# A four-layer graph network on one core: statistics of the head in parts, four buffers for the last places, memsets in five parts, the residual updated unit by unit

## The chip, the core and the metric

The kernel runs on one core of a Trainium2 chip. The core has a tensor engine (PE, whose weight loads are listed apart as PEld), a vector engine (DVE), an activation engine (ACT), a general engine (POOL) and a queue engine (SP) that here only issues DMAs. The metric is the device time of one execution in microseconds (us), lower is better. A kernel is executed several times, and the median is compared.

## What is computed

The reference holds 12,500 nodes with 128 features and 200,000 edges, and applies four graph layers one after the other. Each begins with a layer norm of every node's row, followed by a relu, and adds its result to `x`:

```python
h = jnp.maximum(_layernorm(x, axis=-1), 0.0)
x = x + _L0_gnn_ref(h, edge_weight, bases, w_comp, src, dst, edge_type_8)
h = jnp.maximum(_layernorm(x, axis=-1), 0.0)
x = x + _L1_gnn_ref(h, edge_attr_3, edge_weight, src, dst, 12500, ...)
h = jnp.maximum(_layernorm(x, axis=-1), 0.0)
x = x + _L2_gnn_ref(h, src, dst, edge_attr_128, ...)
h = jnp.maximum(_layernorm(x, axis=-1), 0.0)
x = x + _L3_gnn_ref(h, src, dst, W1, b1, W2, b2)
```

Layer 0 multiplies a node's row by one of eight relation matrices, each a weighted sum of four base matrices, and sums `row[src] * edge_weight` into the destinations. Layer 1 makes the messages with a small network of edge lengths and directions. Layer 2 multiplies the source's projected row by a network of 128 edge values, sums by the *source-sorted* places, and ends in its own layer norm with gamma and beta. Layer 3 is two graph convolutions, `relu(agg @ W + b) + features`, with degrees as norms; its own input is added twice more at its end, which is the residual (`h + features`, `x + ...`) that the change touches.

## The kernel before

The 12,500 nodes lie as 100 blocks of 128 rows; X, the node features, stays in SBUF for the whole run (128 x 100 x 128). Four blocks are a unit, and there are 25 units. Edges come in 196 groups of eight tiles of 128. A0 and A1 are two 128 x 12800 accumulators, which also serve as scratch; WORK is a shared scratch tile cut into named pieces (`hT`, `hrow`, `t0row`, `stat` and so on). PSUM's eight banks are BANK0 to BANK7. The program is written out by hand for each engine in its own order, and engines wait for each other by counting semaphores. No scheduler stands between.

The stages are, in order of time:

- **The head**, until about 274 us. SP loads the inputs. DVE sets up the edge windows (L815 to L831), builds the eight relation matrices `wall` (32 instructions, L844 and L846), makes small constants (L848 to L863) and copies a product of two weights (L865). Then it takes the statistics of all 100 blocks of X (`row_stats`, L886, in order of the four pieces `X_PARTS` in which X is loaded), numbers the edges (L901 to L920), and turns the statistics into the norm (`finish_stats`, L871 to L880, with a square root on ACT, L628). Only then the copying loop runs: ACT makes normed rows of a unit (`h_rows`, L666), PE transposes them (`turn`, L1501), DVE copies the transposed unit out of PSUM (`turned_rows`, L931), and PE multiplies each block by the eight relation matrices (`relations`, L1511 and L1512, two products of 128 x 512). ACT copies one half of the result (L674) and DVE the other (`half_rows0`, L937) into one of two `t0row` slots, and SP stores the slot to the table in HBM (L386).
- **Passes 0, 1, 3 and 4**: POOL gathers table rows for each group of edges by indirect DMAs (L607, 32 an iteration into a ring of four groups), PE sums them into windows by selection matrices, and DVE adds the windows to A0 (and A1).
- **Pass 2**: the messages of layer 2 are scattered into 384-row cells in HBM (L560) and later read back a unit of five blocks at a time (`load_cells`, L480), matched and summed (`matches` L1289, `cell_sums` L1702, `add_cells` L1299 and L1300). The last side of the cells is read after the last scatter, in 20 units (`last_units`), with two buffers `cellb`. DVE also takes each unit's statistics there (L886).
- **Boundaries between the passes**: ACT stages the accumulator, PE projects it (`project`), DVE adds it to X and takes statistics (`sums`), `finish_stats` makes the norm, and DVE writes table rows, which SP stores. Meanwhile POOL sets A0 to zero for the next pass: once before the first pass (L541), once after pass 0 and once after pass 3 (L618, both after all 25 units are staged), and once after pass 2 (L591, after the last cells are added). DVE waits for the zeros (`s_zero0`) at the start of the next pass.
- **The layer-3 tables**: `rows3` (L1444) scales the rows of layer 3's input by the degrees, unit by unit. After pass 3, `conv_rows` makes the second table (L1458, L1461, L1465), and one instruction of 128 x 12800 (L1480) adds twice the input to X, before pass 4.

## Time and profile before

| What | us |
|---|---|
| Median of 3 runs | 10805.07 |
| Lowest and highest | 10802.54, 10807.81 |
| The profiled execution | 10808.91 |
| Its span in the trace | 10806.8 |

The page of the profile lists the busy time of each engine, the span in 40 slices, the chain of work that ended last, and the costliest groups of instructions. POOL is busy for 70% of the span, PE for 66%, DVE for 43% and ACT for 14%. A timeline row reads: start in us, duration in us, engine, line, operation, output <- input, shape, count, and in brackets the idle time of that engine just before, with what ended it. A queue engine is written SPq. A share of the chain says how much of the span an engine or line held up, not how busy it was.

### The profile page before, as it was taken

The page shows a single profiled execution, that of the slowest core. Times are in us where ns is not written, and L with a number is a line of the kernel's source. Part 1 is how long each engine was busy: PE and PEld are TensorE (multiplying, and loading weights), DVE is VectorE, ACT ScalarE, POOL GpSimd, SP SyncE. Part 2 cuts the span into 40 slices and gives each one's busy share as a digit, 9 for nine tenths or more (in the row PEclk, how much of TensorE's full clock was granted, in tenths as well). Part 3 has the DMA queues.
Part 4 walks back from the last instruction along what each step waited for, and adds up shares of the span by engine and source line. Part 5 has one row for each costly group of instructions (what it writes and reads, how often), then busy time and mean ns, then how long its engine had stood idle before and what let it go on. Part 6 is the DMA issues. An engine that isn't in the chain of part 4 may idle for free.

```text
span 10806.8 us, 143341 instructions
## 1 busy us (share of the span) xinstructions
PE 7178.3 (66%) x40894; PEld 5878.5 (54%) x40894; DVE 4692.7 (43%) x10809; ACT 1524.4 (14%) x2652; POOL 7568.5 (70%) x7880
## 2 busy tenths in 40 slices
PE   6788888878888888778888883444444443333334
PEld 3455555557777777667777772444444433333333
DVE  5555555566666666545555556333333331110112
ACT  3111111121111111422222222000000010000001
POOL 0777777757777777477777770777777757777775
PEclk9666666678988898889999996555555555555555
DMA  6222222223333333346666653222222222222222
GB/s 242 64 62 62 61 62 62 61 69 78 76 77 78 78 75 80 98 154 192 191 192 189 193 185 101 53 53 53 53 53 53 53 60 53 53 53 53 53 53 66
DMA packets 663456, 971.43 MB, mean 90 GB/s; under 512 B 275916, under 2 KB 470796, under 8 KB 663150
## 3 DMA queue, kind: packets, MB, share of 16 engines
q0 software_dynamic: 251008, 515.91, 17.5%
q1 hardware_dynamic: 412224, 453.38, 14.6%
q10 hardware_dynamic: 144, 1.32, 0.0%
q8 instruction: 21, 0.34, 0.0%
q14 instruction: 59, 0.48, 0.0%
HBM read 729.64 MB, written 240.34 MB: 90 GB/s over the span
## 4 chain that ended last, share of the span: by engine, by line
POOL 52%; issue 21%; PE 14%; DMA 6%; DVE 5%; DVEq 1%; POOLq 1%; ACT 1%; ACTq 0%; SPq 0%
POOL WORK L607 47%; POOL cells L560 5%; PE BANK L1557 3%; PE BANK L1702 3%; DMA WORK<-tab,IDX 2%; PE BANK L1690 2%; PE BANK L1680 2%; DMA cells<-WORK,IDX 1%; PE BANK L1672 1%; PE BANK L1511 1%; PE BANK L1512 1%; DMA tab<-WORK 1%; PE BANK L1526 1%; DMA A<-cells 1%; DVE A L1247 0%
## 5 line engine op out<-in xcount | busy, mean ns | idle before, releaser
L607 POOL DMA_INDIRECT WORK<-tab,IDX x6272 | 5950.8, 949 | 2273.5 <-issue 2185.6
L1557 PE MATMUL BANK<-WORK 128*128 128x80 f32 x9408 | 2067.9, 410 | 2487.3 <-DMA WORK<-tab,IDX 2487.1
L1557 PEld LDWEIGHTS BANK<-WORK 128*128 128x128 f32 x9408 | 1955.7, 316 | 2719.6 <-issue 2228.0
L560 POOL DMA_INDIRECT cells<-WORK,IDX x1568 | 1544.8, 985 | 502.7 <-issue 459.5
L997 DVE TENSOR_TENSOR A<-A,BANK 128x80 f32 x784 | 185.7, 237 | 2682.1 <-PE BANK L1557 2573.9
L1631 PEld LDWEIGHTS BANK<-WORK 128*128 128x128 f32 x6272 | 840.1, 210 | 449.8 <-DVE WORK L1183 287.5
L1631 PE MATMUL BANK<-WORK 128*128 128x80 f32 x6272 | 839.0, 292 | 224.6 <-DVE WORK L1183 224.1
L1610 PE MATMUL BANK<-B2S,ONES 128*128 128x128 bf16 x3136 | 711.3, 227 | 0.0
L979 DVE TENSOR_TENSOR WORK<-BANK,DREL 128x640 f32<-128x640 f32 x784 | 636.5, 817 | 47.5 <-DVE BANK L1201 23.7
L1690 PE MATMUL BANK<-A 80*128 80x128 f32 x3136 | 475.5, 298 | 267.4 <-DVE A L1247 267.4
L1680 PEld LDWEIGHTS BANK<-R,A 128*128 128x128 f32 x3136 | 527.1, 199 | 225.3 <-issue 208.5
L1619 PE MATMUL BANK<-R,WORK 128*128 128x128 f32 x3136 | 617.1, 321 | 0.0
L1690 PEld LDWEIGHTS BANK<-A 80*128 80x128 f32 x3136 | 413.4, 205 | 294.1 <-issue 290.2
L1526 PE MATMUL BANK<-WORK,ONES 128*128 128x500 bf16 (+4 forms) x2156 | 565.6, 440 | 0.0
L1680 PE MATMUL BANK<-R,A 128*128 128x128 f32 x3136 | 563.7, 303 | 0.0
L1619 PEld LDWEIGHTS BANK<-R,WORK 128*128 128x128 f32 x3136 | 522.5, 209 | 22.3 <-issue 1.1
L1334 DVE TENSOR_TENSOR WORK<-A,BANK 128x512 f32<-128x512 f32 x392 | 268.4, 685 | 549.0 <-ACT A L752 523.9
L1171 DVE TENSOR_TENSOR WORK<-WORK,BANK 128x384 f32<-128x384 f32 x392 | 215.8, 550 | 564.4 <-DMA WORK<-tab,IDX 559.9
L1672 PE MATMUL BANK<-A,CW 128*128 128x512 f32 x784 | 437.2, 641 | 21.9 <-DMA A<-tab 21.9
L1526 PEld LDWEIGHTS BANK<-WORK,ONES 128*128 128x128 bf16 x2156 | 289.6, 140 | 289.2 <-issue 234.8
L747 ACT ACTIVATE A<-BANK,R 128x512 f32<-128x512 f32 x392 | 269.3, 687 | 1221.7 <-PE BANK L1672 1221.7
L1082 DVE TENSOR_TENSOR WORK<-BANK,WORK 128x1024 bf16<-128x1024 f32 (+1 forms) x392 | 415.5, 1102 | 21.2 <-issue 20.6
(221 smaller groups left out, 8815.6 us busy)
## 6 DMA issues: line engine op xcount, KB each, us to landing
A<-cells SPq DMA_DIRECT2D x140, 975.0 KB, 5.8
WORK<-tab,IDX POOLq DMA_INDIRECT x6272, 2.5
A<-in_rbf SPq DMA_DIRECT2D x196, 512.0 KB
tab<-WORK SPq DMA_DIRECT2D x100, 512.0 KB, 2.6
cells<-WORK SPq DMA_DIRECT2D x50, 780.0 KB, 6.2
A<-drow_d SPq DMA_DIRECT2D x196, 160.0 KB
tab<-WORK SPq DMA_DIRECT2D x100, 256.0 KB, 2.3
cells<-WORK,IDX POOLq DMA_INDIRECT x1568
```

The lines of the kernel that those rows point to most:

```text
L560: pool.indirect_dma_start(cells, bass.IndirectOffsetOnAxis(IDX[:, j // 2, c:c + 1], 0), ring2[:, j, t, :], None).then_inc(rows_out[j], 16)
L607: pool.indirect_dma_start(ring[:, j, t, :], None, tabs[p], bass.IndirectOffsetOnAxis(IDX[:, j // 2, c:c + 1], 0))\
L979: eq = v.tensor_tensor(at, iota_p[:, 0:W].unsqueeze(1).to_broadcast([P, GT, W]), group_tiles(DREL, i, j).unsqueeze(2).to_broadcast([P, GT, ...
L1082: last = v.tensor_tensor(oh[:, :, at:at + wide], iota_p[:, 0:wide].unsqueeze(1).to_broadcast([P, GT, wide]), group_tiles(dst_bits[:, k], i ...
L1526: return mm(bank[:, NB * (lo - at):NB * (hi - at)], ONES[:, :], blocks[:, t, :].unsqueeze(1).to_broadcast([P, hi - lo, NB]), start=start, ...
L1557: last = mm(BANK[4 + j % 2][:, 0:W], ring[:, j, t, :], sel[:, j % 2, t, :], start=(t == 0), stop=(t == GT - 1))
L1610: return mm(to, ONES[:, :], B2S[:, k, :], start=False, stop=True)
L1619: mm(to, h2[:, 128 * t:128 * t + 128], res("w2p")[:, 128 * s:128 * s + 128], start=True, stop=False)
L1631: last = mm(BANK[4 + j % 2][:, P * a:P * a + W], msg1[:, s, t, 128 * a:128 * a + 128], sel[:, j % 2, 4 * s + t, :], start=(s == 0 and t == ...
L1672: mm(BANK[s][:, :], CW[:, :], rbf_t[:, j % 2, 512 * s:512 * s + 512], start=True, stop=True).then_inc(c_mm, 1)
L1680: mm(to, hs2[:, s, 128 * t:128 * t + 128], res("w2t"), start=True, stop=False)
L1690: last = mm(BANK[4 + s][:, 128 * t:128 * t + 128], pick[0:W, j % 2, 128 * (4 * s + t):128 * (4 * s + t + 1)], twin[0:W, j % 2, :], start=T ...
```

## The change

The change has five places.

1. **The head.** DVE now builds `wall` first, copies the product (L865 before), takes the statistics of the first six units alone, finishes their norm, and enters the copying loop. The other 19 units' statistics are taken inside it, one unit after each of the first three block copies of a unit; their norm is finished in three parts after units 2, 4 and 6. The edge windows are set up after unit 8 (`window_setup`), the constants after unit 10, the edge numbers after unit 12, and the source blocks after unit 14. The loop of DVE and ACT is written out for 25 units. SP loads the early weights and the first piece of X ahead of `dst`, and issues the stores of `drow_d` and `idx0` after 36 pairs of table stores. Some small tiles move to another piece of WORK.
2. **The last places.** `cellb` has four buffers, two of them in the piece of A0 that held the radial inputs; in `last_units` a load waits for the unit four before it.
3. **Memsets.** The three of A0 that follow a pass are issued in five parts of 128 x 2560 each. Those after pass 0 and pass 3 follow the staging of five units each; that after pass 2 follows the normed rows of layer 3 (units 1, 5, 9, 13 and 17).
4. **The residual.** `rows3` adds twice the input to X for each unit, after it has written the unit's table row; the large instruction after `conv_rows(4)` is gone.

The diff, cut to its core (`...` marks what is left out):

```diff
+STATS_AFTER = (2, 4, 6)
...
-        cellb = A0[:, 7424:7424 + 2 * UC * 3 * ROWW].rearrange("p (s c w) -> p s c w", s=2, c=3 * UC)
+        cellb = [A0[:, at:at + UC * 3 * ROWW].rearrange("p (c w) -> p c w", c=3 * UC)
+                 for at in (7424, 7424 + UC * 3 * ROWW, 0, UC * 3 * ROWW)]
...
-            return UNITS2 // 2 * (SPANS * q + h - 1)
+            return UNITS2 // 2 * (SPANS - 1) * q + UNITS2 // 4 * q + UNITS2 // 2 * (h - 1)
...
-            sp.dma_start(dst_i, dst).then_inc(s_dst, 16)
             sp.dma_start(work(EARLY_FROM, EARLY_N), early).then_inc(s_early, 16)
             for c, (lo, hi) in enumerate(X_PARTS):
+                if c == 1:
+                    sp.dma_start(dst_i, dst).then_inc(s_dst, 16)
                 sp.dma_start(X[:, lo:hi, :], x[lo:hi].rearrange("b p f -> p b f")).then_inc(s_x[c], 16)
...
-            with sp.Fori(0, NB // 2) as i:
+            def store_pair(i):
                 for s in range(2):
                     sp.wait_ge(row0_a, 2 * i + s + 3)
                     sp.wait_ge(row0_v, 2 * i + s + 3)
                     sp.dma_start(tab0_v[ds(2 * i + s, 1)].rearrange("b p f -> (b p) f"), t0row[:, s])\
                       .then_inc(row_out[s], 16)
+            with sp.Fori(0, 36) as i:
+                store_pair(i)
+            sp.wait_ge(s_rows16, 1)
+            sp.dma_start(drow_d.rearrange("(p g) n -> p (g n)", g=2), dstl_s).then_inc(s_rows_out, 16)
+            sp.wait_ge(s_idxc, 1)
+            sp.dma_start(idx0.rearrange("i p t -> p i t"), idx_i.rearrange("p (i t) -> p i t", t=IT)).then_inc(s_idx0, 16)
+            with sp.Fori(0, NB // 2 - 36) as i:
+                store_pair(i + 36)
...
+            def load_cells(side, u, done, cu, k, slots=2):
                 sp.wait_ge(part_done, done)
                 apart(sp)
-                sp.wait_ge(cell_mm, 2 * cu + 2)
-                sp.dma_start(cellb[:, k].rearrange("p (s c) w -> p s (c w)", s=UC),
+                sp.wait_ge(cell_mm, 2 * (cu - slots) + 6)
+                sp.dma_start(cellb[k].rearrange("p (s c) w -> p s (c w)", s=UC),
...
+                last = units_done(q, SPANS)
+                for k in range(4):
+                    load_cells(0, k, (SPANS + 1) * (q + 1), last + k, k, 2 if k < 2 else 4)
+                with sp.Fori(0, UNITS2 // 4 - 1) as i:
+                    for k in range(4):
+                        load_cells(0, 4 * i + k + 4, (SPANS + 1) * (q + 1), last + 4 * i + k + 4, k, 4)
...
-                    pool.memset(A0[:, :], 0.0).then_inc(s_zero0[3], 1)
+                    for c in range(5):
+                        pool.wait_ge(normed, UNITS + 4 * c + 1)
+                        pool.memset(A0[:, c * NP // 5:(c + 1) * NP // 5], 0.0).then_inc(s_zero0[3], 1)
...
-                    pool.wait_ge(staged, 2 + units_before(p + 2, STAGED))
-                    pool.memset(A0[:, :], 0.0).then_inc(s_zero0[p + 1], 1)
+                    for c in range(5):
+                        pool.wait_ge(staged, 2 + units_before(p + 1, STAGED) + UNITS // 5 * (c + 1))
+                        pool.memset(A0[:, c * NP // 5:(c + 1) * NP // 5], 0.0).then_inc(s_zero0[p + 1], 1)
...
+            root(0, 0)
+            for u in range(UNITS + 2):
+                for c, (lo, hi) in enumerate(X_PARTS):
+                    if UB * u == lo:
+                        act.wait_ge(s_norm, norms(0, c))
+                if u < UNITS:
+                    h_rows(0, u, u % 2)
+                if u >= 2:
+                    half_rows0(u - 2, u % 2)
+                    if u - 2 in STATS_AFTER:
+                        root(0, STATS_AFTER.index(u - 2) + 1)
...
+            def finish_stats(which, part=None):
+                lo, hi = (0, NB) if part is None else X_PARTS[part]
                 cells_too = UNITS2 * nq if which == 3 else UNITS2 * nq + UNITS if which > 3 else UNITS
...
+                v.wait_ge(stats, hi // UB if which == 0 else UNITS * min(which, 3) + cells_too)
+                here = slice(lo, hi)
+                step(v.tensor_tensor(mean[:, here], stat[:, here, 1], stat[:, here, 4], ALU.add))
+                step(v.tensor_tensor(dif[:, here], stat[:, here, 1], stat[:, here, 4], ALU.subtract))
...
+            def x_stats(u):
+                for c, (lo, hi) in enumerate(X_PARTS):
+                    if UB * u == lo:
+                        v.wait_ge(s_x[c], 16)
+                row_stats(lambda b: x_block(UB * u + b), UB * u)
...
+            first_units = X_PARTS[0][1] // UB
+            for u in range(first_units):
+                x_stats(u)
+            finish_stats(0, 0)
+            turned_rows(0, 0, 0)
+            for u in range(UNITS):
+                if u + 1 < UNITS:
+                    turned_rows(0, u + 1, (u + 1) % 2)
                 for b in range(UB):
-                    v.wait_ge(made0, UB * u + b + UB + 2)
-                    v.wait_ge(row_out[b % 2], stored(0, 0) + 16 * (UB // 2 * u + b // 2))
-                    v.tensor_copy(t0row[:, b % 2, 512:1024], BANK[5 + 2 * (b % 2)][:, :]).then_inc(row0_v, 1)
-            ahead(v, 1, lambda u, s: turned_rows(0, u, s), half_rows0)
+                    half_rows0(u, b)
+                    later = first_units + 3 * u + b
+                    if b < 3 and later < UNITS:
+                        x_stats(later)
+                if u in STATS_AFTER:
+                    finish_stats(0, STATS_AFTER.index(u) + 1)
+                if u == 8:
+                    window_setup()
+                if u == 10:
+                    constants()
+                if u == 12:
+                    edge_numbers()
...
+                loads = [pairs_done(q, SPANS)] * 2 + [UNITS2 // 4 * q] * 2
                 def unit(u, i, k, more):
+                    after, turns = (k + 1) % 4, i + (k + 1) // 4
                     add_cells(u, cu + u, 0, 6)
                     if more:
-                        matches(cu + u + 1, loads + i + k + 1, 1 - k, 0)
+                        matches(cu + u + 1, loads[after] + turns + 1, after, 0)
                     add_cells(u, cu + u, 1, 5)
...
+                some = X[:, ds(UB * u, UB), :]
+                v.scalar_tensor_tensor(out=some, in0=A1r[:, ds(UB * u, UB), :], scalar=2.0, in1=some,
+                                       op0=ALU.mult, op1=ALU.add).then_inc(affine, 1)
...
-            step(v.scalar_tensor_tensor(out=X[:, :, :], in0=A1r, scalar=2.0, in1=X[:, :, :], op0=ALU.mult, op1=ALU.add))
             plain_pass(4)
+            v.wait_ge(affine, 2 * UNITS)
             each_unit(v, conv_rows(5, "gb2"))
```

Two places show the order of the instructions. On DVE in the head, from the copy of the product on (L865 before), the statistics of all blocks followed, and at the end of the edge numbers the norm of all 100 blocks ahead of the first transposed unit (L931):

```order
L917 CAST A<-A 128x1568
L918 TENSOR_SCALAR A<-IOB,R 128x128
L919 MEMSET A 128x5
L920 MEMSET A 64x1
L871 TENSOR_TENSOR WORK<-WORK 128x100
L872 TENSOR_TENSOR WORK<-WORK 128x100
L873 TENSOR_TENSOR WORK<-WORK 128x100
L874 TENSOR_TENSOR WORK<-WORK 128x100
L875 TENSOR_SCALAR WORK<-WORK 128x100
L876 SCALAR_TENSOR_TENSOR WORK<-WORK 128x100
L879 RECIPROCAL WORK<-WORK 128x100
L880 SCALAR_TENSOR_TENSOR WORK<-WORK 128x100
```

In the changed kernel the same engine goes from the copy of the product (L852 there) by 24 statistics and a norm of 24 blocks to the first two transposed units (L963) and the first block copy (L968):

```order
L852 COPY CW<-BANK 128x128
L875 BN_STATS WORK<-X 128x6 x24
L860 TENSOR_TENSOR WORK<-WORK 128x24
L861 TENSOR_TENSOR WORK<-WORK 128x24
L862 TENSOR_TENSOR WORK<-WORK 128x24
L863 TENSOR_TENSOR WORK<-WORK 128x24
L864 TENSOR_SCALAR WORK<-WORK 128x24
L865 SCALAR_TENSOR_TENSOR WORK<-WORK 128x24
L868 RECIPROCAL WORK<-WORK 128x24
L869 SCALAR_TENSOR_TENSOR WORK<-WORK 128x24
L963 COPY WORK<-BANK 128x512 x2
L968 COPY WORK<-BANK 128x512
```

What stood ahead of the loop (edge windows, constants, 76 statistics, edge numbers) now stands between its copies. After unit 12, for example, DVE copies a transposed unit, four halves, and then numbers the edges (L933, L934, L938):

```order
L963 COPY WORK<-BANK 128x512
L968 COPY WORK<-BANK 128x512 x4
L933 TENSOR_REDUCE A<-A 98x2
L934 TENSOR_TENSOR A<-A 98x2048
L938 SCALAR_TENSOR_TENSOR A<-A 128x1568
L963 COPY WORK<-BANK 128x512
```

The second place is DVE at the table of layer 3 (`rows3`) and just ahead of pass 4. Before, the body for one unit ended with its table row (L1444), and ahead of pass 4 stood the one large addition to X (L1480), here with the last rows of `conv_rows` and the copy that opens the pass (L1062):

```order
L1458 TENSOR_TENSOR WORK<-WORK,R 128x512
L1461 SCALAR_TENSOR_TENSOR WORK<-WORK,A 128x512
L1465 TENSOR_TENSOR WORK<-WORK,DEG 128x512
L1480 SCALAR_TENSOR_TENSOR X<-A,X 128x12800
L1062 CAST BANK<-IOB 128x128
```

Now `rows3` has a second instruction for each unit (L1503 there), here its loop and its last unit:

```order
L1499 TENSOR_TENSOR WORK<-A,DEG 128x512
L1503 REGISTER_ALU
L1503 SCALAR_TENSOR_TENSOR X<-A,X 128x512
L330 REGISTER_ALU
L330 COMPARE_AND_BRANCH
L1499 TENSOR_TENSOR WORK<-A,DEG 128x512
L1503 SCALAR_TENSOR_TENSOR X<-A,X 128x512
L1116 CAST BANK<-IOB 128x128
```

The work on X has moved from ahead of pass 4 to the stretch ahead of pass 3, in 25 pieces.

## Rows read from the trace of the kernel before

**Rows 1.** Page, part 4: shares of the chain that ended last, by engine.

```profile
POOL 52%; issue 21%; PE 14%; DMA 6%; DVE 5%; DVEq 1%; POOLq 1%; ACT 1%; ACTq 0%; SPq 0%
```

**Rows 2.** Timeline of DVE, head: start us, us, engine line operation, [idle before <-releaser].

```profile
8.53 0.98 DVE L815 CAST DREL<-A 128x1568 f32<-128x1568 int32 x1 [8.40 <-DMA A<-in_dst]
...
19.60 0.29 DVE L844 TENSOR_SCALAR WORK<-WORK 128x128 f32<-128x128 f32 x1 [1.03 <-issue]
...
31.48 0.23 DVE L848 CAST IOB<-WORK 128x128 bf16<-128x128 f32 x1
...
37.97 0.29 DVE L865 COPY CW<-BANK 128x128 f32<-128x128 f32 x1
...
38.30 0.87 DVE L886 BATCH_NORM_STATS2 WORK<-X  x4
...
69.14 2.27 DVE L901 TENSOR_REDUCE A<-A 98x2 f32<-98x2048 int32 x1
...
77.92 0.33 DVE L871 TENSOR_TENSOR WORK<-WORK 128x100 f32<-128x100 f32 x1
...
82.42 0.26 DVE L880 SCALAR_TENSOR_TENSOR WORK<-WORK 128x100 f32<-128x100 f32 x1
...
93.50 0.69 DVE L937 COPY WORK<-BANK 128x512 f32<-128x512 f32 x1 [1.25 <-DMA tab<-WORK]
```

**Rows 3.** Windows 30 to 40 us: busy of each engine, PEclk, DMA share, GB/s.

```profile
30.00:40.00 10.00, 0.00 (x0) 0.00 (x0) 8.77 (x33) 0.00 (x0) 0.00 (x0) 1.00 1.08 212
```

**Rows 4.** Timeline of SP in the head, the last input load.

```profile
39.43 0.43 SPq L375 DMA_DIRECT2D A<-in_eweight  x1
```

**Rows 5.** DMA issues, 0 to 50 us: count, KB each, us to landing.

```profile
A<-in_eweight SPq DMA_DIRECT2D x1, 784.0 KB, 5.9
```

**Rows 6.** DMA issues, 60 to 300 us.

```profile
tab<-WORK SPq DMA_DIRECT2D x100, 512.0 KB, 2.6
...
idx<-A SPq DMA_DIRECT2D x1, 784.0 KB, 6.1
```

**Rows 7.** Chain of waits, 85 to 110 us, in order of time.

```profile
96.25 0.86 PE BANK L1512 x2
```

**Rows 8.** Timeline of PE in the last places, its first two units.

```profile
6498.58 4.17 PE L1702 MATMUL BANK<-A 128*128 128x129 f32 x18 [37.53 <-DVE A L1289]
...
6504.86 2.28 PE L1702 MATMUL BANK<-A 128*128 128x129 f32 x18 [0.77 <-DVE A L1289]
```

**Rows 9.** Timeline of DVE in the last places: the first half's addition, three units.

```profile
6513.18 0.56 DVE L1299 TENSOR_TENSOR A<-A,BANK 128x384 f32 x1 [0.26 <-PE BANK L1702]
...
6517.63 0.56 DVE L1299 TENSOR_TENSOR A<-A,BANK 128x384 f32 x1 [0.26 <-PE BANK L1702]
...
6609.81 0.55 DVE L1299 TENSOR_TENSOR A<-A,BANK 128x384 f32<-128x384 f32 x1
```

**Rows 10.** Windows 6503 to 6513 us, columns as in rows 3.

```profile
6503.00:6513.00 10.00, 6.97 (x60) 6.58 (x60) 8.25 (x22) 0.00 (x0) 0.00 (x0) 1.00 0.62 201
```

**Rows 11.** Timeline of POOL after pass 0.

```profile
2294.48 10.77 POOL L618 MEMSET A<- 128x12800 f32 x1 [14.35 <-ACT WORK L640]
```

**Rows 12.** Timeline of DVE after pass 0, in finish_stats.

```profile
2301.00 4.32 DVE L875 TENSOR_SCALAR WORK<-WORK 128x100 f32<-128x100 f32 x1
```

**Rows 13.** Timeline of DVE after pass 2.

```profile
6612.66 9.97 DVE L1117 TENSOR_SCALAR DEG<-DEG 128x100 f32<-128x100 f32 x1
...
6624.27 0.21 DVE L875 TENSOR_SCALAR WORK<-WORK 128x100 f32<-128x100 f32 x1
```

**Rows 14.** Timeline of DVE in rows3.

```profile
6733.29 1.47 DVE L1444 TENSOR_TENSOR WORK<-A,DEG 128x512 f32 x2 [2.15 <-DMA tab<-WORK]
```

**Rows 15.** Timeline of POOL ahead of pass 4.

```profile
8771.52 10.76 POOL L618 MEMSET A<- 128x12800 f32 x1 [68.43 <-ACT WORK L640]
...
8782.52 10.54 POOL L607 DMA_INDIRECT WORK<-tab,IDX  x1 [0.23 <-issue]
```

**Rows 16.** Timeline of DVE ahead of pass 4.

```profile
8778.75 13.48 DVE L1480 SCALAR_TENSOR_TENSOR X<-A,X 128x12800 f32<-128x12800 f32 x1
```

217 lines of the change are left out of this document (104 added, 113 removed).

## The prediction

> **What bounds the kernel now.** I read the shares of the chain first. POOL holds 52% of it [rows 1], nearly all by the gathers of the four gather passes, which the change does not touch. I then read the stretches between the passes on the timelines, engine by engine, because only there does the change move work. The reader is to see in them which wait ends last. In the head it is DVE's serial preparation until 82.4 us, and after it the two products of PE for each block, 0.86 us each with no gap [rows 2, 7]. In the last places DVE and PE wait for a load every second unit [rows 9]. After passes 0 and 2 DVE stands in `finish_stats` or ahead of it until POOL's memset is over [rows 11 to 13]. Ahead of pass 4 POOL's first gather takes 10.54 us [rows 15], while DVE runs one instruction of 13.48 us [rows 16]. Five terms follow. They lie one after the other in time and every stage starts from the end of the last, so they add.
>
> **Memset after pass 0: 4.1 us less.** The single-source instruction L875 takes 4.32 us [rows 12] and ends at 2305.3, just when the memset begun at 2294.48 ends (10.77 us) [rows 11]. Elsewhere it takes 0.21 [rows 13]. In five parts of about 2.15 us (10.77 / 5), each after five staged units, the last begins at about 2294.5, where the whole one begins now, and ends at 2296.7, 4.3 us ahead of L875. The saving is 4.32 - 0.21 = 4.1. The parts run beside additions into X and statistics. I take this as free, since a two-source instruction is not held by a memset: the one of 13.48 us began inside POOL's (8771.52 + 10.76 = 8782.3) and still ran at 12800 / 13.48 = 950 elements per us [rows 15, 16], and these have two sources too or read one row for statistics. If the parts hold DVE after all, the 4.1 is lost.
>
> **Memset after pass 2: 9.7 us less.** Two small instructions, one of them L1117, wait side by side 9.97 us for the memset [rows 13]. Without it they need about 0.2 each, together less than 0.3 more than one. 9.97 - 0.3 = 9.7. The memset moves beside `rows3`, whose instructions have two sources in SBUF, the kind of rows 16, so again I take nothing for it. Its last part follows unit 17 of 25, so it ends ahead of the next pass.
>
> **Residual: 10.1 us less ahead of pass 4.** The first gather takes 10.54 instead of some 0.94, and ends 0.8 us after the 13.48 us instruction (8793.06 against 8792.23) [rows 15, 16]. I read that DVE holds back POOL's making of descriptors. Without the instruction the gather saves 9.6 us. It began at 8782.52, 0.23 after the end of the memset, which now ends earlier. The last table store, issued near 8779 and 2.6 us to landing by the median of rows 6, lets it start at about 8782.0: 0.5 more. Bounds: 9 and 10.7. What is added in `rows3` is 25 instructions of 128 x 512, 0.7 us each as the two table rows of the same size (1.47 / 2), 17 us in all. DVE writes two rows in 1.47 and is idle 2.15 us for their stores in each pair of units [rows 14]. Two additions of 0.7 fit into 2.15 us, since the row is written and its store issued ahead of the addition. The last addition lies beside the last store. I take 0; were it not hidden at all it would be 17 us, which the 2.15 us of idle time in each pair rule out, so the bound I keep is 2.
>
> The Trainium skill (SBUF — State Buffer, § Who interferes with whom) says that a probe saw `tensor_tensor` with two SBUF sources not hold back a DMA issued by GpSimd, as making descriptors needs the write interface. By that rule something else held the first gather and this term is 0. The trace here speaks against the rule: the gather's end follows the instruction's end by 0.8 us.
>
> **Last places: 20 us less.** The same addition begins at 6513.18 in the third unit and at 6609.81 in the twentieth [rows 9]: 96.6 / 17 = 5.68 us per unit. A unit that finds its cells loaded takes 6517.63 - 6513.18 = 4.45 us, of which DVE's and PE's work leave next to nothing idle. With four buffers the load is issued three units (13 us) ahead. The DMA share is 0.62 at 201 GB/s [rows 10], that is about 320 GB/s at a share of 1; 975 KB per unit in 4.45 us is 224 GB/s, so bandwidth suffices. 19 cycles x 1.23 = 23.4. Against it stands that PE works some halves at the lower clock: its 18 matmuls took 4.17 us at first and 2.28 after (granted clock 1.00 in that window) [rows 8, 10]. The 5.68 includes such halves and the 4.45 none, and I cannot say that they all go. I take 20, bounds 13 and 23.5.
>
> **Head: 16.7 us less.** Until now the third block's copy, the first that needs a freed slot, stands at 93.50 [rows 2]. DVE's new way there is `wall` (31.48 - 19.60 = 11.9), the copy of the product, six units of statistics (0.87 each plus little, 5.5), one norm (77.92 to 82.68, 4.8), and about 7 us for the first unit through ACT, PE and the copies. Begun at 10 us, where the weights arrive latest, this makes 40. But the loads decide: DMA is full there (share 1.08 in 30 to 40 us) [rows 3], the last input is issued at 39.43 and lands 5.9 later, at 45.3 [rows 4, 5], and the first table store stands behind it in the same queue. It lands at about 47, the third copy follows at 47.3. Start: 93.5 - 47.3 = 46.2 us earlier.
>
> From it goes what now stands between the copies. DVE's idle time ahead of a copy is 1.25 us [rows 2], so a step of D costs D - 1.2, at best D - 2.3 if PE's second pair of banks absorbs more, at worst D.
> - Edge windows: from 8.53 to 19.60 - 1.03 = 18.57, D = 10.0, costs 8.8.
> - Constants: 37.97 - 31.48 = 6.5, costs 5.3.
> - Edge numbers and source blocks: 77.92 - 69.14 = 8.8 in two steps, costs 6.4.
> - Three norms: 24 to 28 columns for 100 and no table load; half of the 4.8, so 2.4 each, costs 3.6.
> - Nineteen statistics of 0.87 in idle times of 1.25: 0.
> - PE falls idle for some 8 us once and restarts at the lower clock: 4.17 - 2.28 = 1.9 [rows 8].
> - The store of `idx0`, 6.1 us to landing against 2.6 for a table store [rows 6], stands between table stores: 3.5.
>
> Sum 29.5, so 46.2 - 29.5 = 16.7. With the best slack and no restart it is about 25, with the worst about 3. I take 16.7 by the idle time of the row.
>
> The Trainium skill (TensorE: Matmul & The Clock Gate, § Part 1) has the idle array fall to half rate until activity releases it. That would charge 1.9 us for each of the three long steps, not only for the longest: 3.8 more, and 12.9 for the head. The rows show the restart once, at the start of the last places; no row here shows one in the copying loop.
>
> **The sum.** 4.1 + 9.7 + 10.1 + 20 + 16.7 = 60.6 us. The profiled execution took 10808.9 us and would take 10748.3. It stands 3.8 us above the median of the runs, so I forecast a median of 10744.
>
> **The rivals.**
> - The head gives nothing. Every step costs its full D (10.0 + 6.5 + 8.8 + 7.2 = 32.5), PE restarts cold after all seven steps (13.3) and `idx0` costs 6.1: 51.9 against 46.2, so 5.7 us slower. For it speaks that PE is the bound there with no gap [rows 7], so lost PE time is not won back; against it, DVE's idle time before each copy and the second pair of banks. The total is 43.9 - 5.7 = 38.2: 10767.
> - The last places are bound otherwise: slow halves on PE stay, or the loads come one after the other at about 5 us each. Then 13: 10751. Against it speaks the second unit of each pair, which ran in 4.45 us.
> - The large addition was not what held the gather. Then 10.1 falls away: 10754. Against it speaks the 0.8 us between the two ends.
> - The other side, slower: after the step of 10 us in the copying loop PE stays at its lower clock for the rest of the head. A block of two products then takes 3.44 instead of 1.72, 1.7 us more. The 64 blocks after unit 8 would cost 110 us: 10744 + 110 = 10854. The change turns slower by a measurable amount from about 82 / 1.7 = 48 blocks at the lower clock. For it: the clock does fall after a wait [rows 8]. Against it: there it was back within one half unit, and PE is busy without gaps here.
> - The change doesn't do what it says, as when a wait keeps the loads of the third and fourth buffer back or a memset part still overlaps DVE's single-source instructions. Without the last places and the two memset terms, 26.8 remain: 10778.
>
> **How the numbers follow.** I give my forecast 0.62, the head without gain 0.14, the last places bound otherwise 0.10, the gather 0.07, the slower case 0.03 and the change without its effects 0.04. The range should hold eight in ten. All best ends together are 4.1 + 9.8 + 10.7 + 23.5 + 25 = 73 (10732), all worst ends 0 + 9 + 7 + 13 + 3 = 32 (10773). As several durations that I add lie in stretches not yet seen in this order, I go from 10724 to 10774, which leaves out the last two cases. A measurement of this kernel can tell 0.2% from no change, 21.6 us, so faster means under 10783. All cases but the slower one lie there: faster 0.95, same 0.02, slower 0.03.
>
> **What would show it.** Right: first gather of pass 0 some 17 us earlier; third block copy near 47; a gap of about 9 us in the products after unit 8; the last places' units near 4.5 us with no wait for a load; L875 after pass 0 and L1117's counterpart near 0.2; the first gather of pass 4 near 1 us. `rows3` keeps its 3.6 us per pair. Wrong: gaps in the loop beyond the steps, a third copy after 50, units of 5 us or more, or a first gather that is again ten times as long as the next. The forecast fails as a whole if one of the long passes changes its length, since 10 us per group over 784 groups outweighs all that is counted here.

## The result, and the profile after

The changed kernel takes 10758.34 us (median of 5 runs, 10755.5 to 10759.71) against 10805.09 for the kernel before (five runs here, three in the table before): 0.9954 of its time, 95% interval 0.9942 to 0.9965. That is 46.7 us less. Forecast were 60.6 less and a time of 10744; the range of 10724 to 10774 holds it. The profiled execution took 10759.48 us, its span 10757.6 us, 49.2 less than before. The page's shares of the chain hardly move (before: [rows 1]):

```profile
POOL 50%; issue 20%; PE 16%; DMA 7%; DVE 4%; DVEq 1%; SPq 1%; POOLq 1%; ACT 1%; ACTq 0%
```

So the page alone tells little. The landmarks on the timelines tell more: the same event in both traces, and how much earlier it now comes.

| event | before | after | earlier by | forecast up to here |
|---|---|---|---|---|
| head over (first iota cast) | 274.05 | 267.42 | 6.6 | 16.7 |
| first gather after pass 0 | 2359.98 | 2348.64 | 11.3 | 20.8 |
| first scatter (pass 2) | 4466.45 | 4455.69 | 10.8 | 20.8 |
| last scatter | 6488.16 | 6483.62 | 4.5 | 20.8 |
| last unit's addition | 6609.81 | 6580.52 | 29.3 | 40.8 |
| statistics after pass 2 begin | 6622.86 | 6583.85 | 39.0 | 50.5 |
| first gather of pass 3 | 6746.02 | 6705.43 | 40.6 | 50.5 |
| second gather of pass 4 | 8793.36 | 8743.55 | 49.8 | 60.6 |

Differences between the lines give most terms, measured for forecast: head 6.6 for 16.7, scatter pass 6.2 longer for 0, last places 24 for 20 (29.3 less the 5.3 by which their first match comes earlier), memset after pass 2 9.7 for 9.7, `rows3` 1.6 for 0. Two are read at the instructions themselves, as their lines hold other work too: memset after pass 0 4.1 for 4.1 (the norm there takes 3.42 us instead of 7.55) and first gather of pass 4 9.6 for 10.1. Far off are two terms, the head and the scatter pass.

The head on VectorE (columns: start us, us, engine, line and operation, in brackets the idle time before it and its releaser; L968 is `half_rows0`'s copy, L963 the copy of a unit's transposes):

```profile
36.64 0.69 DVE L968 COPY WORK<-BANK 128x512 f32<-128x512 f32 x1 [2.72 <-PE BANK L1569]
...
47.95 0.69 DVE L968 COPY WORK<-BANK 128x512 f32<-128x512 f32 x1 [7.75 <-DMA tab<-WORK]
...
114.23 0.97 DVE L891 CAST DREL<-A 128x1568 f32<-128x1568 int32 x1
...
124.80 1.28 DVE L968 COPY WORK<-BANK 128x512 f32<-128x512 f32 x2
129.42 0.69 DVE L968 COPY WORK<-BANK 128x512 f32<-128x512 f32 x1 [3.34 <-PE BANK L1569]
...
139.27 0.22 DVE L912 CAST IOB<-WORK 128x128 bf16<-128x128 f32 x1
...
146.35 1.28 DVE L968 COPY WORK<-BANK 128x512 f32<-128x512 f32 x2
150.96 0.69 DVE L968 COPY WORK<-BANK 128x512 f32<-128x512 f32 x1 [3.34 <-PE BANK L1569]
...
210.08 0.69 DVE L968 COPY WORK<-BANK 128x512 f32<-128x512 f32 x1 [1.06 <-DMA tab<-WORK]
217.34 0.69 DVE L968 COPY WORK<-BANK 128x512 f32<-128x512 f32 x1 [6.57 <-DMA tab<-WORK]
```

Four kinds of hole show: 7.75 us ahead of the third block's copy, the long steps themselves (from 114.23, from 139.27), the wait for PE behind each of them (3.34, ordinarily about 1), and 6.57 at the two index stores. Why PE is late behind a step stands in its own timeline after the windows' step:

```profile
125.63 2.04 PE L1568 MATMUL BANK<-WORK 128*128 128x512 f32 x2 [8.36 <-DVE WORK L968]
127.47 1.91 PE L1569 MATMUL BANK<-WORK 128*128 128x512 f32 x2
129.18 1.13 PE L1568 MATMUL BANK<-WORK 128*128 128x512 f32 x2
130.14 1.02 PE L1569 MATMUL BANK<-WORK 128*128 128x512 f32 x2
```

It was idle for 8.36 us, and its next halves follow each other after 1.84, 1.71 and 0.96 us instead of 0.86. From 125.63 to 131.00, where the four end, are 5.37 us instead of 3.44: 1.9 us for this restart. Behind the constants' step and behind the index stores the same rows of PE are

```profile
147.17 2.05 PE L1568 MATMUL BANK<-WORK 128*128 128x512 f32 x2 [4.83 <-DVE WORK L968]
149.01 1.92 PE L1569 MATMUL BANK<-WORK 128*128 128x512 f32 x2
150.72 1.91 PE L1568 MATMUL BANK<-WORK 128*128 128x512 f32 x2
152.43 1.45 PE L1569 MATMUL BANK<-WORK 128*128 128x512 f32 x2
...
218.18 2.04 PE L1568 MATMUL BANK<-WORK 128*128 128x512 f32 x2 [4.87 <-DVE WORK L968]
220.01 1.79 PE L1569 MATMUL BANK<-WORK 128*128 128x512 f32 x2
```

Counted the same way, as time between starts beyond 0.86 us a half, the loop's five restarts take 2.8 (gap at the start), 1.9 (windows), 3.1 (constants), 1.8 (edge numbers) and 1.7 us (index stores), after idle times of 6.22, 8.36, 4.83, 4.70 and 4.87 us. The windows show the granted clock of these stretches (columns: stretch, PE, PE's weight loads, DVE, ACT and POOL busy, PEclk, DMA share, GB/s):

```profile
100.00:110.00 10.00, 9.17 (x25) 4.10 (x24) 4.95 (x9) 6.14 (x14) 0.00 (x0) 1.00 0.62 253
...
120.00:130.00 10.00, 4.37 (x6) 1.99 (x7) 5.92 (x13) 0.58 (x1) 0.37 (x1) 0.66 0.26 105
...
140.00:150.00 10.00, 5.17 (x10) 2.07 (x9) 7.00 (x21) 1.86 (x5) 0.00 (x0) 0.82 0.33 134
150.00:160.00 10.00, 10.00 (x24) 4.46 (x23) 3.72 (x6) 4.29 (x9) 0.00 (x0) 0.84 0.49 200
...
170.00:180.00 10.00, 10.00 (x23) 4.43 (x23) 3.57 (x6) 3.92 (x8) 0.00 (x0) 0.83 0.59 243
...
210.00:220.00 10.00, 5.13 (x13) 2.21 (x12) 2.67 (x4) 2.67 (x6) 3.95 (x1) 0.91 1.06 239
```

The clock is below full behind each of the three long steps (windows, constants, edge numbers), and again behind the index stores.

The other places came as forecast. On VectorE and on GpSimd:

```profile
2293.79 0.21 DVE L864 TENSOR_SCALAR WORK<-WORK 128x100 f32<-128x100 f32 x1
...
6506.41 0.55 DVE L1353 TENSOR_TENSOR A<-A,BANK 128x384 f32 x1 [0.26 <-PE BANK L1760]
...
6510.79 0.55 DVE L1353 TENSOR_TENSOR A<-A,BANK 128x384 f32 x1 [0.26 <-PE BANK L1760]
...
6580.52 0.55 DVE L1353 TENSOR_TENSOR A<-A,BANK 128x384 f32<-128x384 f32 x1
...
6583.36 0.19 DVE L1171 TENSOR_SCALAR DEG<-DEG 128x100 f32<-128x100 f32 x1
```

```profile
8731.31 2.23 POOL L636 MEMSET A<- 128x2560 f32 x1 [9.63 <-ACT WORK L659]
8742.30 0.95 POOL L624 DMA_INDIRECT WORK<-tab,IDX  x1 [8.76 <-DMA IDX<-in_src]
8743.55 0.94 POOL L624 DMA_INDIRECT WORK<-tab,IDX  x1 [0.30 <-issue]
```

The instruction of 4.32 us [rows 12] takes 0.21, that of 9.97 [rows 13] 0.19. A unit of the last places takes 6510.79 - 6506.41 = 4.38 us and none waits for a load ([rows 9] had 5.68 on average). The first gather takes 0.95 us for 10.54 [rows 15].

### The profile page after: what moved, and what is told of

The parts are those of the page before. It is cut to its first block, busy times and chain, and to the rows that moved or that the text cites. A ratio compares the mean times of both kernels' runs of the same rounds, so it can differ in the third digit from the quotient of the medians.

```text
span 10757.6 us, 142660 instructions
## 1 busy us (share of the span) xinstructions
PE 7193.9 (67%) x40894; PEld 5875.8 (55%) x40894; DVE 4669.2 (43%) x10857; ACT 1524.9 (14%) x2655; POOL 7569.4 (70%) x7892
## 4 chain that ended last, share of the span: by engine, by line
POOL 50%; issue 20%; PE 16%; DMA 7%; DVE 4%; DVEq 1%; SPq 1%; POOLq 1%; ACT 1%; ACTq 0%
POOL WORK L624 45%; PE BANK L1615 6%; POOL cells L575 5%; DMA WORK<-tab,IDX 4%; PE BANK L1760 3%; PE BANK L1748 2%; PE BANK L1738 2%; DMA tab<-WORK 1%; PE BANK L1730 1%; DMA cells<-WORK,IDX 1%; PE BANK L1584 0%; DVE A L1301 0%; PE BANK L1568 0%; PE BANK L1668 0%; POOLq L611 0%
## 5 line engine op out<-in xcount | busy, mean ns | idle before, releaser
L1033 DVE TENSOR_TENSOR WORK<-BANK,DREL 128x640 f32<-128x640 f32 x784 | 635.5, 816 | 55.7 <-issue 26.3
```

The source lines that it names most:

```text
L1033: eq = v.tensor_tensor(at, iota_p[:, 0:W].unsqueeze(1).to_broadcast([P, GT, W]), group_tiles(DREL, i, j).unsqueeze(2).to_broadcast([P, GT, ...
```

## The experiments

### The four parts apart

Each part alone, put into the kernel before. Runs of the kernel before beside them: 31, median 10809.99.

```diff
 e1: the head's part of the diff alone
 e2: the last places' part alone (cellb in four, cell_in in four, load_cells and last_units;
     the four semaphores of the window set-up are two there, in the same order of waits)
+    for c in range(5):                                                   # e3: the three memsets alone
+        pool.wait_ge(staged, 2 + units_before(p + 1, STAGED) + UNITS // 5 * (c + 1))
+        pool.memset(A0[:, c * NP // 5:(c + 1) * NP // 5], 0.0).then_inc(s_zero0[p + 1], 1)
+    v.scalar_tensor_tensor(out=some, in0=A1r[:, ds(UB * u, UB), :], ...)  # e4: the residual alone
```

> The kernel before with only the head part of the change (statistics in four parts between the product copies, windows, constants and edge numbers after units 8 to 14, the two index stores after 36 pairs). Theory A (the head's gain in the changed kernel is all it gives, and it is carried through unchanged): 6 to 8 us off, the first iota copy at 267.4, ratio 0.9994. Rival B (the forecast's size, 16.7 us, was right and something of the other parts took it back): the head ends near 257 and the time falls by 16 to 17 us, ratio 0.9985. Third, for the scatter pass: if the head causes its extra 6.2 us, first to last scatter takes 2028 here and the time does not change (ratio 1.0000); if not, 2022.

> The kernel before with only the four buffers for the last places (four semaphores of the window set-up are two here, so that there are enough; their order is as before). Theory A (the last places were held by their two buffers and gain what the changed kernel shows): 24 us off, units of 4.4 us instead of 6.3, ratio 0.9978. Rival B (the gain there comes in part from the other parts, or is given back by transfers of the next pass): 13 to 20 us, ratio 0.9981 to 0.9988. If this part causes the scatter pass's extra 6.2 us, first to last scatter takes 2028 and the gain is 18; if not, 2022.

> The kernel before with only the memsets of the accumulator in five parts, each waiting for the fifth of the staging or of the norm that frees it. Theory A: 4.1 us after pass 0 and 9.7 us after pass 2, none elsewhere, 13.8 off, ratio 0.9987. Rival B (the parts of 2.23 us on GpSimd slow VectorE beside them through the shared memory port, so half is given back): 7 us, ratio 0.9994. Rival C (the stores of the rows after pass 2 stop standing back to back only through the parts, 1.6 more): 15.4 off. Scatter pass: 2028 if this part causes its extra, else 2022.

> The kernel before with only the residual added unit by unit in the row pass after pass 2 instead of in one instruction of 13.48 us before pass 4. Theory A (the large instruction held the first gather of pass 4, 10.54 us, which then takes 1 us): 9.6 us off, and 1.6 more if the row pass's stores come apart through the added work, 9.6 to 11.2, ratio 0.9990. Rival B (an addition with two sources in SBUF does not hold GpSimd's descriptor writing, so the gather is long for another reason): 0 to 1 us off, the first gather still takes 10 us. Rival C (the added 25 additions lengthen the row pass by their own time, 0.6 us each): 5 slower there, 5 off in all.

| run | median | ratio, 95% interval |
|---|---|---|
| head | 10798.32 | 0.9991 (0.9982 to 1.0001) |
| last places | 10788.53 | 0.9981 (0.9972 to 0.9991) |
| memsets | 10797.37 | 0.9989 (0.9979 to 0.9998) |
| residual | 10800.45 | 0.9991 (0.9981 to 1.0000) |

The four ratios multiplied give 0.9952, the whole change has 0.9954: the parts add. Single ratios are too coarse for the terms (the kernel before alone ran from 10797 to 10821, and the intervals of head and residual reach 1), so I read the terms in the profiles. Stages in us, from landmark to landmark; the last places go from their first match to the instruction behind their last statistics (L1117 before, L1171 in the changed kernel):

| profile | head over at | then to first gather after pass 0 | second pass | scatter pass | last places | first gather of pass 4 |
|---|---|---|---|---|---|---|
| before | 274.05 | 2085.9 | 2106.5 | 2021.7 | 115.5 | 10.54 |
| before, again | 274.58 | 2082.7 | 2106.8 | 2023.0 | 116.2 | 10.48 |
| head alone | 267.65 | 2082.7 | 2105.8 | 2022.1 | 117.0 | 10.55 |
| last places alone | 274.80 | 2080.8 | 2108.4 | 2025.3 | 92.0 | 10.54 |
| memsets alone | 274.82 | 2082.7 | 2108.9 | 2021.7 | 120.8 | 10.48 |
| residual alone | 275.28 | 2083.5 | 2106.7 | 2022.8 | 121.2 | 0.95 |
| all but last places | 266.73 | 2083.4 | 2109.5 | 2025.9 | 116.2 | 0.95 |
| changed | 267.42 | 2081.2 | 2107.1 | 2027.9 | 91.6 | 0.95 |
| changed, again | 267.83 | 2082.1 | 2109.3 | 2026.1 | 91.5 | 0.95 |

The head is over at 266.7 to 267.8 in the four kernels that have its part as it is in the change, and at 274.1 to 275.3 in the five without, so rival B of the head's run (an end near 257) is out. The scatter pass of 2028 us comes with none of the parts alone; the last places' part has 2025.3. The last places are the best seen term: 91.5 to 92.0 with four buffers, 115.5 to 121.2 with two, which are also the less steady. The memsets' kernel gives the 4.1 us after pass 0, as there the statistics take 3.42 instead of 7.55; after pass 2 the instruction of 9.97 takes 0.20. Neither the copies beside the parts (last addition of pass 0 to first statistic of `finish_stats`: 39.62 us against 39.61 before) nor `rows3` became longer, so rival B of that run, parts that slow VectorE beside them, is out.

The residual's kernel keeps the memset in one piece and has only the large addition gone; the memsets' kernel keeps the addition and has the memset far away. Their GpSimd rows, of the residual's first:

```profile
8775.41 10.77 POOL L618 MEMSET A<- 128x12800 f32 x1 [68.41 <-ACT WORK L640]
8786.42 0.95 POOL L607 DMA_INDIRECT WORK<-tab,IDX  x1 [0.25 <-issue]
```

```profile
8767.11 2.23 POOL L621 MEMSET A<- 128x2560 f32 x1 [9.64 <-ACT WORK L643]
8778.17 10.48 POOL L609 DMA_INDIRECT WORK<-tab,IDX  x1 [8.83 <-DMA IDX<-in_src]
```

So the long gather goes with the addition and not with the memset. The Trainium skill (SBUF — State Buffer, § Who interferes with whom) has a `tensor_tensor` with both sources in SBUF not hold back descriptors made by GpSimd. The addition here is a `scalar_tensor_tensor` with two such sources, and its first gather takes 10.54 and 10.48 us with it and 0.95 without it, so the rule is not to be carried over to it. The second of these fences also shows why the 0.5 us of an earlier start did not come: the gather waits for its indices, not for the memset.

`rows3` with the first gather behind it takes 47.1, 47.0 and 47.1 us in before, its repeat and the memsets' kernel, and 45.2 to 45.5 in the head's, the last places', the residual's and the changed kernel (from the first row of `rows3` to the first gather of pass 3). As parts that do not touch it have the short form too, its 1.6 us belong to no part.

### Both kernels once more, and the change without the last places

```diff
 e8: the changed kernel, with before's cellb, cell_in, load_cells and last_units
 e11: the kernel before, unchanged      e12: the changed kernel, unchanged
```

> The changed kernel with the last places as in the kernel before (two buffers), everything else changed. Two questions. Scatter pass, first to last scatter: theory A (its 2028 and 2025 us in the two kernels with four buffers against 2021.7 to 2022.8 in the four without belong to the four buffers): 2022 here. Theory B (variation between executions): anything from 2021 to 2028. Last places: with two buffers their length should be between 115.5 and 121.2 as in the four runs without; the whole is 24 to 29 us minus the scatter pass's 3 to 6 slower than the changed kernel, 10778 to 10785.

> The kernel before once more, for a second profile. Of the stages after the head nothing was changed: theory A (their length varies between executions): the second pass (first gather to first scatter, 2105.8 to 2111.3 in ten profiles) and the scatter pass (2021.7 to 2029.0) together differ from this kernel's first profile (4128.2) by more than 3 us, and the last places from 115.5 by more than 2. Rival B (the scatter pass depends on the kernel): 2021.7 within 1, last places 115.5 within 1.

> The changed kernel once more, for a second profile. Scatter pass, first to last scatter: theory A (varies between executions of one kernel): differs from its first profile's 2027.9 by more than 2, as low as 2023. Theory B (the kernels with four buffers have it longer by their code): 2025 to 2029, since six profiles with four buffers average 2026 and the two of the kernel before read 2021.7 and 2023.0. The head should end within 1 us of 267.4 and the last places within 1 us of 91.6 in either.

Without the last places' part the median is 10779.51, 0.9970 of the kernel before beside it (0.9960 to 0.9981) where the changed kernel has 0.9954. That is 17 us by the ratios and 21 by the medians, which come from different sets of runs. The last places take 116.2 us there, within the 115.5 to 121.2 expected. The other question was the scatter pass. With two buffers six profiles give 2021.7, 2022.1, 2021.7, 2022.8, 2023.0 and 2025.9, mean 2022.9; with four, eight profiles give 2027.9, 2025.3, 2024.9, 2026.8, 2029.0, 2023.2, 2025.8 and 2026.1, mean 2026.1. One kernel read twice differs by 1.3 (before) and 1.9 (changed). Both repeats moved less than the theory of variation asked for. In the kernel before, second pass and scatter pass together moved by 1.7 us and the last places by 0.7, where more than 3 and more than 2 were expected. In the changed kernel the scatter pass moved by 1.9, where more than 2 was expected. The rival, that the pass depends on the kernel, missed in the kernel before too (it allowed 1 us) and held in the changed one (2025 to 2029). The means stand 3.2 apart, the ranges overlap, and the run without the four buffers lies with those that have them. The two new buffers are not touched in that pass. So the cause of the 6.2 us stays open: neither the buffers nor variation between executions is shown to make so much. Differences of this size stand between kernels in other stages too, which no part touches: from the head's end to the first statistic after pass 0 it is 2021.0 us (last places alone) to 2027.9 (all but last places), with 2025.5 and 2022.4, 3.1 apart, in the two profiles of the kernel before; the second pass takes 2105.8 to 2109.5.

### Where the head's gain went

The lead of the n-th block's copy over the same copy of before, in us, shows where in the head it is spent. Each value is one start subtracted from another, at the second copy of the unit; within a unit the values mostly differ by some tenths. The kernels of the five runs below stand beside it.

| at | changed | split | split, index stores in parts | all in parts | stores on ACT's queue | loads late, whole |
|---|---|---|---|---|---|---|
| unit 1 | 43.6 | 44.7 | 43.8 | 54.7 | 44.3 | 53.1 |
| unit 8, before the windows | 40.0 | 40.1 | 39.7 | 49.5 | 40.6 | 37.3 |
| unit 17, before the index stores | 13.7 | 38.9 | 39.1 | 46.9 | 14.8 | 7.2 |
| unit 20 | 6.8 | 30.5 | 39.2 | 47.1 | 9.5 | 0.5 |

In the changed kernel 3.6 go for the three norms between units 1 and 8, 26.3 for the four steps, 6.8 for the stores. The ratios of these kernels have intervals that touch or overlap their neighbours', so what follows rests on the end of the head, which lies between 266.7 and 267.8 us in the four kernels with the change's head.

```diff
-                if u == 8:
-                    window_setup()
...
+                    elif u > 6 and pieces:      # one instruction behind each block's copy
+                        pieces.pop(0)()
```

> The changed kernel with the four long steps of VectorE in the head (windows after unit 8, constants after 10, edge numbers after 12, source blocks after 14) taken apart: one instruction, at most 1.8 us, behind each block's copy from unit 7 on. Theory A (each long step costs its length less 1.2 us of slack, and then 1.9 us because TensorE starts again at half clock): the four steps' 25 us of measured loss fall to under 4, TensorE's clock stays granted through the head's middle, head end 20 to 24 us earlier (near 245), time near 10736. Rival B (VectorE has no room between the copies, and the pieces push the copies back by their own sum, about 22 us): head end unchanged within 3 us. Rival C (the table stores are at the DMA engines' limit, so a faster TensorE waits for them): 8 to 12 us.

Measured: 10737.51 us, ratio 0.9929 (0.9912 to 0.9946), head over at 243.70, 23.7 us ahead of the changed kernel's. Theory A holds: the steps cost 1.2 instead of 26.3, and the same stretches run at full clock:

```profile
120.00:130.00 10.00, 9.75 (x29) 4.33 (x29) 8.10 (x12) 4.36 (x10) 0.00 (x0) 1.00 0.63 258
...
140.00:150.00 10.00, 10.00 (x28) 4.69 (x27) 5.32 (x12) 4.81 (x10) 0.00 (x0) 1.00 0.71 291
```

VectorE does the same work in both, here in 45 instructions, most of them under 1 us and the longest 1.78. Its idle 1.2 us in each of 100 blocks is there to be filled, but a step takes the slack of one block only.

The index stores and the late loads were then moved to the other queue, whole:

```diff
+                    if u - 2 == 17:             # e6, on ACT instead of SP
+                        act.dma_start(drow_d..., dstl_s)
+                        act.dma_start(idx0..., idx_i...)
+                    if u - 2 == 3:              # e7, on ACT; src after 5, etype after 7, eweight after 9
+                        act.dma_start(dstl_i, dstl).then_inc(s_dstl, 16)
```

> The changed kernel with the two stores of the edges' rows and numbers (drow, idx0) issued from ScalarE's queue after unit 17 instead of on SyncE's between the table stores. Theory A (the 6.3 us lost between units 18 and 19 are table stores standing behind the two in one queue): 4 to 6 us off at the head's end, near 262. Rival B (the DMA engines themselves are taken by these 1.2 MB in small pieces, whichever queue issues them): within 1.5 us of the changed kernel's 267.4.

> The changed kernel with the four last loads (dstl, src, etype, eweight, 784 KB each) issued from ScalarE's queue after units 3, 5, 7 and 9 instead of ahead of the first table store. Theory A (VectorE's idle 7.75 us before the third block copy is the first stores behind these loads, and the restart at half clock after it is 1.9 us more): the gap at 40 to 48 us falls under 1 us, and the head ends 7 to 9 us earlier, near 259. Rival B (the same bytes must be moved beside the table stores, which already fill 290 GB/s, so each load costs its 2 to 3 us later): 0 to 2 us off. Rival C (the long steps have slack before them that takes the gain up): under 3 off although the gap is gone.

Stores on ACT's queue: 10761.51 us, no gain that the times show (0.9952, 0.9936 to 0.9969). The head is over at 264.54, 2.9 us earlier, which neither theory A (4 to 6) nor rival B (within 1.5) gave. Of this 1.1 stood already at unit 17, ahead of the stores. Between units 17 and 20 they cost 5.3 instead of 6.8: most of the loss is there whichever queue issues them, and about 1.5 us went with SP's queue. The Trainium skill (DMA: Bandwidth & Descriptors, § Issuing engines are not separate DMA queues) says the same: transfers of all issuers run on the same 16 engines; the trace agrees with these 5.3 us. Loads late and whole: 10766.51 us (0.9957, 0.9941 to 0.9974). The gap before the third copy is gone (lead 53.1), and every single load took 3 to 5 us back, as here, just behind the issue of the first (ACT's and VectorE's rows):

```profile
65.38 0.59 ACTq L700 DMA_DIRECT2D A<-in_dstl  x1
```

```profile
68.18 0.69 DVE L973 COPY WORK<-BANK 128x512 f32<-128x512 f32 x1 [1.72 <-DMA tab<-WORK]
73.32 0.69 DVE L973 COPY WORK<-BANK 128x512 f32<-128x512 f32 x1 [3.67 <-DMA tab<-WORK]
...
77.85 0.69 DVE L973 COPY WORK<-BANK 128x512 f32<-128x512 f32 x1 [1.69 <-PE BANK L1574]
```

None of the three theories had it: 9.5 us more lead at unit 1, about 16 lost later, head over at 273.88. The last of the rows shows a part of the reason: after the wait for the store PE itself is late. It restarts there after 3.19 us of idle, which takes 1.8 us by the same count.

The same transfers in parts, between the table stores on SP's queue, in the split kernel:

```diff
+            for i in range(NB // 2):
+                store_pair(i)
+                if 2 <= i < 2 + len(late):              # e10 only: 19 parts of the four loads
+                    late[i - 2]()
+                if 32 <= i < 34:
+                    sp.dma_start(drow_g[:, i - 32], dstl_h[:, i - 32]).then_inc(s_rows_out, 16)
+                if 36 <= i < 43:                        # a seventh of idx0, 112 KB
+                    sp.dma_start(idx0[c:c + per]..., idx_i...[:, c:c + per]).then_inc(s_idx0, 16)
```

> The split kernel (one instruction of the four long steps behind each block) with the store of the edges' rows in two parts after pairs 32 and 33 and that of the edges' numbers in seven parts of 112 KB, one behind each pair of table stores from pair 36 on. In the split kernel the two stores cost 8.3 us between units 17 and 19. Theory A (the cost is one block of 1.2 MB that leaves TensorE without free banks and lets its clock fall; in parts it fits into the third of the DMA engines' time that is free, 0.63 to 0.77 busy there): the 8.3 fall to 1 to 3 us, head end 237 to 239, time near 10731. Rival B (the DMA engines' time itself is what is lost, whatever the grain): still 7 to 8, head end 243 to 244, no change.

> As the one before, and the four last loads of the edges in 19 parts of 112 to 196 KB, one behind each pair of table stores from pair 2 on, so that the first table stores stand behind the features' loads alone; the pieces for the edges' rows follow those for the constants. Theory A (with late loads whole, the start was 9.6 us better and each load cost 3 to 6 us; in parts they fit): head end another 6 to 9 us earlier, 228 to 232, time 10720 to 10726. Rival B (the bytes cost their time anyway): the start gains 9.6 and the 19 parts lose 8 to 10, head end as in the run before within 2 us, time equal.

Index stores in parts: 10726.82 us (0.9924, 0.9908 to 0.9939), head over at 234.26. The 8.3 us of the split kernel fall to nothing (39.1 to 39.2 in the table), below theory A's 1 to 3. The ratio alone does not show the step (0.9929 and 0.9924); the head's end does, 9.4 us earlier. The rows of the windows in which the parts run:

```profile
190.00:200.00 10.00, 10.00 (x28) 4.57 (x27) 4.51 (x7) 4.89 (x11) 0.00 (x0) 1.00 0.96 326
200.00:210.00 10.00, 10.00 (x31) 4.88 (x30) 4.73 (x8) 5.09 (x11) 0.06 (x1) 1.00 0.97 329
```

The DMA share is 0.96 and 0.97 and PE has no gap and full clock. All in parts: 10719.94 us (median of 5, 10718.06 to 10723.3; 0.9917, 0.9904 to 0.9931), head over at 226.25, which is below the 228 to 232 that theory A gave. The parts of the loads are not quite free: the lead over the run before falls from 10.9 us at unit 1 to 7.9 at unit 20, where whole loads had lost about 16. VectorE's rows where the changed kernel had its gap of 7.75 us:

```profile
38.62 0.69 DVE L986 COPY WORK<-BANK 128x512 f32<-128x512 f32 x1 [0.27 <-PE BANK L1581]
40.32 0.69 DVE L986 COPY WORK<-BANK 128x512 f32<-128x512 f32 x1 [0.22 <-PE BANK L1581]
...
47.97 0.69 DVE L986 COPY WORK<-BANK 128x512 f32<-128x512 f32 x1 [0.60 <-DMA tab<-WORK]
```

The Trainium skill (Perfetto Trace Analysis, § DMA Optimizations) advises smaller sections where the DMA engines are generally idle. The trace agrees and goes further: they were busy at 0.63 to 0.71 in the rows of the split kernel, and at a share of 0.97 the parts of the index stores still cost nothing.

This last kernel, the changed one with its head taken into pieces, beats both: 90 us under the kernel before run beside it, and 38 under the changed one by their medians, which are of different sets of runs (ratios 0.9917 and 0.9954).

## Why the prediction was right, and where not

- **Memset after pass 0 (4.1) and after pass 2 (9.7): right** in size and cause, in the changed kernel and alone.
- **Residual (10.1): 9.6.** The mechanism was right, and the experiment shows it: addition and gather are bound together. Wrong was the step "lets it start at about 8782.0: 0.5 more": the start waits for the indices' load.
- **`rows3` unchanged: right.** 25 additions cost nothing there, in the stretch's 45.2 to 47.1 us.
- **Last places (20): 24**, just above the bounds of 13 to 23.5, and 26 by the means of all profiles (six of 117.8, 91.6). The deduction of 3.4 for PE halves at the lower clock was wrong: behind the first unit's no half was slow (2.28 and 1.50 us). In the kernel before, the later slow halves stand behind waits for loads (3.01 and 3.79 us for 2.28, after 2.63 and 3.12 us of idle time), and they went with these waits. The unit of 4.45 us that the prediction read from [rows 9] was the right number, and 4.36 came.
- **Head (16.7): 6.6**, the step that failed. Its start, forecast from the loads, was good (third copy at 47.95 for 47.3), the norms cost 3.6 for 3.6 and the statistics nothing. Mis-sized were these terms:
  - "PE falls idle for some 8 us once and restarts at the lower clock: 1.9". It restarts five times: at the start behind the gap of 7.75 us, behind the windows, the constants and the edge numbers, and behind the index stores. D - 1.2 + 1.9 gives 10.7, 7.2 and 6.9 for the three steps, measured 10.3, 8.0 and 6.7. The step of 2.5 us without a restart (source blocks) cost 1.3, its D - 1.2. The gap at the start took 1.9 of the lead. So the start, the constants and the edge numbers cost 6.2 more than forecast and the windows 0.4 less: 5.8 us.
  - The index stores: 3.5 for 6.8. The term compared two latencies, and the store of `idx0` took 8.4 us to land here instead of 6.1. What counts is how long the table stores stand still (6.57 us of idle time at one copy), and the restart behind it.
  - The third copy's 0.65 us.

  Together 5.8 + 3.3 + 0.65 = 9.8 of the difference of 10.1; about 0.3 is the rounding of these readings.
- The rule of the Trainium skill (TensorE: Matmul & The Clock Gate, § Part 1), by which the idle array falls to half rate and which at the 1.9 of [rows 8] would charge each long step, was named in the prediction and set aside for want of a row. Its 12.9 would have been nearer, and 11.0 with the one at the start. The rows now show it: 5.37 us for four halves, granted clock 0.66 to 0.84 behind all three steps. They show too that 1.9 us is not the price of every restart.
- **The long passes unchanged**: the pass after pass 0 and the later gather passes were, within 1 us. The scatter pass came 6.2 longer, which takes back more than the last places gave above their forecast. This step failed, and its cause stays open: one kernel read twice differs by 1.3 or 1.9 there, and by 3.1 between the head's end and the first statistic after pass 0. The sum of single durations had no term for such differences.
- The sum by terms: 60.6 - 10.1 (head) - 6.2 (scatter) + 4 (last places) + 1.6 (`rows3`) - 0.5 (gather) = 49.4, measured 49.2 in the spans. The time fell into the range although the head and the scatter pass missed by 16.3 together, since the range was wide and the last places and `rows3` gave 5.6 that no step had forecast. That part is luck.

Of the rivals, "the head gives nothing" had more of the mechanism than the forecast: it charged the restart at all seven steps. The rows show it at three of the seven, and at two places that are no steps, the gap at the start and the index stores.

## What to carry to other kernels

Work put into an engine's idle time should go in pieces of about that idle time, one in each cycle; here they were at most 1.78 us beside 1.2 us of slack. As one step of D it costs D less the slack of one cycle, and a long one TensorE's restart at half clock on top: here 26.3 us for work that cost 1.2 in pieces. The same holds for transfers beside a steady stream of stores. Whole on another queue, the two index stores (1.2 MB) still cost 5.3 us; in nine parts of 112 and 196 KB behind pairs of stores they cost nothing, and the four loads of 784 KB about 3 us instead of 16.

## What I had not expected of the hardware

- With parts of 112 KB (in the run with the index stores in parts) the DMA engines ran at a share of 0.96 to 0.97 and 326 to 329 GB/s for 20 us without holding up the table stores, whose median to landing went from 2.6 to 2.7 us. The same 1.2 MB whole stopped a table copy for 6.57 us, at a share of 1.06 and only 239 GB/s in that window.
- A restart of TensorE has no fixed price, and the longest idle time is not the dearest: 1.9 us after 8.36 us of idle, 3.1 after 4.83. The same step varies too: behind the windows it took 1.9 us in the changed kernel and 3.0 in the one without the last places' part, both after 8.36 us of idle. After the step of 2.5 us (0.91 us of idle) there was none.
- A long stage differed by 3.1 us between two profiles of one kernel (2025.5 and 2022.4) and by up to 7 between kernels (2021.0 to 2027.9), where single instructions repeat to some hundredths (10.48 to 10.55 for the held gather). A smaller difference of one such stage between two profiles is not evidence by itself.
